# Repeated bias-table products on TensorE in the second attention's steps and in the drain

**Profile.** The page is one execution under the profiler, slowest core; times in us unless marked ns, Lnnn a source line. Parts: engine busy times, 40 slices in busy tenths (PEclk is TensorE's granted clock), DMA queues, the critical chain, the costliest instruction groups (busy, mean ns, idle before and its releaser), DMA issues.

```text
span 272.5 us, 4842 instructions
## 1 busy us (share of the span) xinstructions
PE 226.9 (83%) x1683; PEld 163.7 (60%) x1683; DVE 167.0 (61%) x455; ACT 112.6 (41%) x255; POOL 102.7 (38%) x108
## 2 busy tenths in 40 slices
PE   7899998999999989898879929788958347999940
PEld 3695565665757574744768828686947233686620
DVE  0547848485858594958677774589693634075660
ACT  1201332344444435365956353655342222265410
POOL 7001131212020203032356475449866222128575
PEclk9779999999999999999775977597795755599985
DMA  5851813211414141593772939966131100631000
GB/s 158 285 203 33 282 50 95 64 48 62 167 60 168 60 168 60 167 118 78 66 120 57 97 77 148 92 59 56 29 35 26 23 19 26 167 85 34 21 23 2
DMA packets 73913, 24.44 MB, mean 90 GB/s; under 512 B 61929, under 2 KB 70568, under 8 KB 73762
## 3 DMA queue, kind: packets, MB, share of 16 engines
q1 hardware_dynamic: 71554, 21.40, 39.1%
q0 software_dynamic: 864, 1.33, 1.6%
q10 hardware_dynamic: 1472, 1.41, 1.5%
HBM read 13.78 MB, written 10.53 MB: 89 GB/s over the span
## 4 chain that ended last, share of the span: by engine, by line
PE 49%; DVE 15%; issue 10%; POOL 9%; SPq 7%; DMA 6%; ACT 4%; POOLq 0%; ACTq 0%; DVEq 0%
PE ps L803 5%; PE ps L648 4%; PE ps L618 4%; PE ps L607 4%; PE ps L662 3%; SPq L405 3%; DMA vtm<-o_scr 3%; POOL nB L519 3%; PE ps L638 2%; POOL nA L491 2%; PE ps L832 2%; PE ps L693 2%; PE ps L891 2%; SPq L422 2%; DVE sB L1282 2%
## 5 line engine op out<-in xcount | busy, mean ns | idle before, releaser
L491 POOL TENSOR_TENSOR nA<-eA,iA 128x1024 f32<-128x1024 f32 x8 | 15.5, 1933 | 83.0 <-DVE iA L1187 83.0
L618 PE MATMUL ps<-mT,xTa 128*64 128x512 f32 x128 | 29.2, 597 | 3.7 <-DVE zs L1229 3.7
L963 ACT ACTIVATE Zs<-ps 128x512 f32<-128x512 f32 x32 | 18.8, 596 | 28.3 <-PE ps L618 28.3
L607 PE MATMUL ps<-xTa,gT 128*128 128x128 f32 x224 | 26.4, 276 | 0.0
L607 PEld LDWEIGHTS ps<-xTa,gT 128*128 128x128 f32 x224 | 25.6, 192 | 1.0 <-issue 1.0
L509 POOL TENSOR_TENSOR pA<-sB,mB 128x512 f32<-128x512 f32 x16 | 16.8, 1049 | 18.9 <-DVE mB L1286 18.9
L803 PE MATMUL ps<-vbd,pT 128*128 128x128 f32 x128 | 23.4, 360 | 0.5 <-ACT pT L1010 0.4
L803 PEld LDWEIGHTS ps<-vbd,pT 128*128 128x128 f32 x128 | 22.6, 273 | 1.0 <-issue 1.0
L519 POOL TENSOR_TENSOR nB<-eA,mk 128x512 f32<-128x512 f32 x16 | 20.4, 1298 | 4.3 <-ACT eA L1023 4.2
L1245 DVE TENSOR_REDUCE mA<-ps 128x16 f32<-128x1024 f32 x8 | 9.8, 1225 | 17.0 <-PE ps L648 15.2
L618 PEld LDWEIGHTS ps<-mT,xTa 128*64 128x64 f32 x128 | 9.3, 136 | 18.0 <-issue 13.5
(11 more groups left out here) (200 smaller groups left out, 461.1 us busy)
## 6 DMA issues: line engine op xcount, KB each, us to landing
bkt<-xt SPq DMA_DIRECT2D x8, 520.0 KB, 3.6
qk_scr<-qk SPq DMA_DIRECT2D x8, 384.0 KB, 2.5
qk<-qk_scr SPq DMA_DIRECT2D x16, 192.0 KB, 5.2
w<-in_w SPq DMA_DIRECT2D x1, 2048.0 KB
xt<-in_c_fill SPq DMA_DIRECT2D x1, 975.0 KB, 5.8
wq<-in_wq SPq DMA_DIRECT2D x2, 258.0 KB, 3.9
wk<-in_wk ACTq DMA_DIRECT2D x2, 256.0 KB, 3.8
xTa<-in_xT SPq DMA_DIRECT2D x2, 256.0 KB, 4.3
```

The source lines that it names most:

```text
L491: pool.tensor_tensor(nA[:, par, :].rearrange("p (h k) -> p h k", k=SEQ), eA[:, :, :], over(iA[:, :], SEQ), ALU.mult).then_inc(sem("nA_done ...
L607: mm = pe.matmul(ps[:, q, (h % 4) * P:(h % 4 + 1) * P], gT[:, h, :], xTa[:, i, :], start=True, stop=True)
L618: mm = pe.matmul(ps[w * SEQ:(w + 1) * SEQ, k, :], xTa[:, j, b * SEQ:(b + 1) * SEQ], mT[:, w, n * 4:(n + 1) * 4, :], start=True, stop=True)
L963: act.activation(Zs[:, b, g:g + 4, :].rearrange("p g e -> p (g e)"), bank((q + 2) % 4), ACT.Copy).then_inc(sem("Z_ev"), 1)
```

**Timings so far.**

- median of 3 runs: 274.08 us (270.46 to 274.22)
- the profiled execution's own time: 274.44 us
- its span: 272.5 us
- mean granted TensorE clock: 0.851
- TensorE busy with products: 226.9 us (83%)
- VectorE, ScalarE, GpSimd busy: 167.0, 112.6, 102.7 us

**Task.**

```python
x = _layernorm(x + _L0_attn_ref(x, ...))      # 16 heads of 64, ALiBi bias, causal
x = _layernorm(x + _L0_xattn_ref(x, ctx, ctx, side, side, ...))  # 16 heads of 8, keys and values from ctx
x = _layernorm(x + _L0_ffn_ref(x, ...))       # 8 experts, each token goes to the best one
...
# inside _L0_xattn_ref
scores = jnp.einsum('bhqd,bhkd->bhqk', Q, K) * NORM
attn = jax.nn.softmax(scores + attn_mask, axis=-1)
attn = attn * attn_mask1
val = jnp.einsum('bhqk,bhkd->bhqd', attn, V).reshape(b, Q.shape[2], -1)
return val @ wo_w.T + wo_b
```

**Patch.** A helper `stay_awake(n)` repeats a bf16 product of the bias tables, 76 rows by 384 columns, into columns of bank 1 that nobody reads at that time. It is called with 4 in each of steps 4 to 8 and with 8 in each of steps 9 to 13, behind the scores and the rank product and ahead of the transpose of `vtm`. In steps 9 to 12 four more stand behind the gate product. The wait ahead of the first block is for the copy of an earlier transpose out of the same bank.

```diff
+            def stay_awake(n):
+
+                for k in range(n):
+                    pe.matmul(ps[:, 1, P:512], bl[:, :], br[:, 0, 0:512 - P], start=True, stop=True)
+
             def phase_bc(s, par, between=None):
                 b, c, d = s - 1, s - 2, s - 4
                 r, q6 = s - 5, s - 6
...
                     pe.matmul(ps[:, 7, P:P + E], tri[:, :], oh[:, q6, :], start=False, stop=True).then_inc(sem("rank_done"), 1)
+                if s > 3:
+
+                    need(pe, "x2T_ev", r - 1)
+                    stay_awake(4 if s <= ITEMS else 8)
                 if live(d):
...
                     pe.matmul(ps[:, 7, 0:E], x2T[:, :], wR[:, :], start=True, stop=True).then_inc(sem("logit_done"), 1)
+                    if s > ITEMS:
+                        stay_awake(4)
```

**Effect.** The kernel now needs 1.9% more time.

The kernel took 277.89 us (median of 4 runs, 275.35 to 278.77) against 274.04 us before (4 runs, 270.46 to 274.22): a ratio of 1.019 with an interval of 1.014 to 1.025. The change made it slower. The profiled execution took 277.3 us, its span is 275.5 us and its mean granted clock 0.861, higher than the 0.851 of before.

What follows compares the result with a forecast made beforehand. After the second attention, one chain through TensorE, VectorE, GpSimd, ScalarE and value-row transfers was taken to set the end. Gains near 7 us less costs gave net about -4 us with the clock held; predicted 270.5 us, range 266.5 to 275.5.

Steps and rivals of the forecast that it cites:

- the clock stays up through the drain: Condition for gains from step 9's value products to the first expert tiles: TensorE's clock stays high, giving near 7 us.
- near 7 us of gains: Step 9's value products 1.4 us, eight old busy-keeping products 1.75, the five before them about 1.1, first tiles about 2.5.
- 3 us of costs: Added products ahead of waiting work: 0.7 to 1.1 us each in steps 12 and 13, another 1 us in steps 4 to 10.
- the tiles: First expert tiles, up to 240 us: expected to gain about 2.5 us if the clock stays up through the drain.
- the first gain: Value products of step 9: expected to give 1.4 us if the clock stays up.
- the five ahead: Five products before the eight old busy-keeping ones, ahead of the expert tiles: expected to give about 1.1 us.
- The cost of 0.7 us for step 13: Drain: eight products take 1.3 us where TensorE waited 0.2 to 0.6 us; steps 12 and 13 cost 0.7 to 1.1 each.
- The costs of the earlier steps: Steps 4 to 10: the GpSimd or VectorE wait hides no new products, later waits swallow most; 1 us in all.
- The other side: Rival: blocks after idle gaps don't hold the clock and run at 1.2 GHz ahead of the transposes; 279.5 us.

**Why the prediction was wrong.**

**The main cause.** The blocks of eight added products in the drain's last three steps, 11 to 13, stand in TensorE's order ahead of the transpose, the gate product and the counts (the products that count each expert's tokens) that the chain waits for, and they ran at 1.2 GHz. Each took 2.58 us on the chain. From the counts of step 12 to those of step 13 it took 5.25 us in place of 3.16, and from there to the last counts 2.77 in place of 0.86. With the blocks of eight of steps 11 to 13 alone taken away, the kernel took 271.39 us, 0.996 of before (0.988 to 1.005), and these two stretches were 3.16 and 0.86 us again, though the granted clock was still 0.50 from 215 to 225 us. From the counts of step 11 to the last counts it then took 8.39 us in place of the change's 14.88, so these three blocks cost 6.49 us. With only the blocks of eight in the drain, it took 279.07 us, 1.019 of before: all of the loss, as much as with all 76 products (1.019).

**The step that failed: "the clock stays up through the drain".** The forecast of 270.5 us summed near 7 us of gains, which needed the clock at 2.4 GHz from step 9 up to the first expert tiles, less 3 us of costs at that clock. The granted clock was 0.63 from 210 to 220 us and 0.50 from 220 to 240 us with the change, although TensorE was busy for 9.31 and 9.85 of 10 us in the last two stretches. So the eight busy-keeping products that the kernel already had ahead of the tiles (the old fillers) took 3.52 us as before, the tiles gave nothing back (the last counts to the end took 46.43 us in place of 45.45), and only the first gain came: the value products of step 9 took 2.08 us in place of 3.44. The Trainium skill, in "TensorE: Matmul & The Clock Gate", section "What's actually happening", says that "the default state is throttled, and activity releases the throttle". By the profile's busy time this trace did not follow it: with TensorE busy for 9.31 and 9.85 of 10 us the clock stayed at 0.50, and the measurement decides.

**A term left out.** The sum had no cost for step 11, whose eight products stand ahead of a transpose as in steps 12 and 13. Against the kernel before, its stretch grew by only 0.76 us (6.86 against 6.10), but the kernel before waited there 1.56 us for the rows of `vtm`. Against the kernel without the eights of steps 11 to 13, where that wait is gone too, it was 2.49 us longer (6.86 against 4.37).

**What the clock would have given.** With the added products on a 128-row tile of ones, in the same places and as wide, the clock was 1.00 from 225 to 245 us and the kernel took 271.08 us against 272.86 us before, a ratio of 0.982 (0.975 to 0.988). The last counts to the end took 41.99 us, 3.5 us less than before, where the forecast had 5.35 us (1.75 for the old fillers, 1.1 for the five ahead, 2.5 for the tiles). The fillers and the five did give that, 1.69 and 1.06 us; the first tile's rows then landed 0.59 us after TensorE was free, and from the first tile's transpose to the end it took 37.34 us in place of 38.52, a gain of 1.18 us. With ones on 76 rows the clock was 0.50 from 225 to 245 us and the time 279.68 us. So gaps in the drain alone are not what kept the clock down, nor the tables' values; with the same ones, the rows of the products made the difference, and why they do stays open.

**The prices of the products were right.** One added product was estimated at 0.33 us at 1.2 GHz and 0.165 us at 2.4 GHz. Measured: 2.58 us and, in step 10, 1.32 us for eight, which is 0.32 and 0.165 us. The cost of 0.7 us for step 13 at the higher clock was right as well: with 128 rows of ones its stretch was 1.53 us against 0.86. For step 12 it stays untested, as its block ran at the lower clock there too.

**The costs of the earlier steps.** Steps 4 to 10 were given about 1 us together. The blocks of four in steps 4 to 8 cost nothing: the stretches between the counts of steps 6 to 9 were 6.97, 9.78 and 6.92 us with the change and 6.97, 9.74 and 6.98 us before, and with these blocks alone the ratio was 0.991. Step 10 alone cost 1.27 us. The four behind the gate product in steps 9 to 12 hid in the wait for VectorE: alone they gave a ratio of 1.002.

**The other side.** The way to a slower time that the prediction named, blocks at 1.2 GHz ahead of the transposes, is what happened, with 2.1 and 1.9 us in steps 12 and 13 where it had 2.6 us each. Its 279.5 us lay near the measured 277.89 by luck. With 2.6 us for each of the two steps, 1.1 for step 9 and 0.4 for each of steps 4 to 8 its terms add up to 8.3 us, which makes 282.4 us. Step 9 gained 1.2 us in place of losing 1.1, the steps before it lost nothing, and steps 10 and 11, which lost 1.27 and 0.76 us, had no term. The ratio of 1.019 lies inside the 2% that the prediction held likeliest (0.57), but on the other side of 1 and not by its mechanism. The way to the slower time was given too small a chance (0.10 for slower by over 2%): the row that bore on it was there. Before the change, eight of the same bias-table products took 3.52 us ahead of the tiles, in a stretch with a busy share of 9.85 of 10 us and a clock of 0.54, so products of this kind had already been seen not to raise it.

**What to carry to other kernels.**

A product added only to keep TensorE's clock up must be shown to do so: read the granted clock in the stretch behind products of the same kind that the kernel already has, and where it stays at 0.50, count each added one at the lower clock's price. Then put it only where the engine waits at least that long for another engine: behind the gate product four of them hid in a wait of more than 1 us, while the eights ahead of a transpose that was nearly ready cost 2.1 and 1.9 us of their 2.58. A clock held up is worth only what stands on the chain afterwards, less the waits that then show; here 3.5 us, with 0.59 us of waiting for a transfer.

**What the runs showed of the hardware that was not expected.**

With the change, TensorE was busy for 9.31 and 9.85 of 10 us from 220 to 240 us and the granted clock stayed at 0.50 in both stretches. In two kernels that differ only in the rows of the added products of ones, 128 against 76, the clock from 225 to 245 us was 1.00 against 0.50, and the medians 271.08 against 279.68 us.

The same instructions at the start ran at a granted clock of 0.66 from 10 to 20 us in one profiled execution and 1.00 in the other; single runs of one kernel must therefore be compared from a common landmark on.
